# TensorE without products of the identity ahead of and behind the first transposes of x

**Trace summary.** How to read it: one execution, slowest core, us unless ns; L and a number is a source line. 1 busy time by engine, 2 the same in 40 slices (tenths; PEclk the granted TensorE clock), 3 DMA queues, 4 the chain that set the end, 5 groups by cost and what they waited for, 6 DMA issues and landing times.

```text
span 380.0 us, 5775 instructions
## 1 busy us (share of the span) xinstructions
PE 372.0 (98%) x1892; PEld 277.3 (73%) x1903; DVE 233.9 (62%) x499; ACT 215.0 (57%) x346; POOL 214.1 (56%) x156
## 2 busy tenths in 40 slices
PE   6999999999999999999999999999999999999996
PEld 6998877898878898778997778888664444444454
DVE  4774674444762532544113625488899998899785
ACT  3545555325582438696557764586547654654653
POOL 3759899790799964699935790002222442442221
DMA  7955778856587771765675687677123465545432
GB/s 219 365 215 183 271 260 243 275 182 220 165 271 263 237 246 58 224 233 191 223 240 213 208 301 254 210 241 250 20 46 73 81 102 124 95 100 125 94 94 85
DMA packets 44414, 71.23 MB, mean 187 GB/s; under 512 B 27364, under 2 KB 27620, under 8 KB 44132
## 3 DMA queue, kind: packets, MB, share of 16 engines
q1 hardware_dynamic: 42212, 66.99, 57.7%
q10 hardware_dynamic: 2176, 3.90, 2.8%
HBM read 57.38 MB, written 7.34 MB: 170 GB/s over the span
## 4 chain that ended last, share of the span: by engine, by line
PE 84%; POOL 7%; DVE 4%; DMA 2%; ACT 2%; issue 1%; POOLq 0%
PE bank L1322 69%; PE bank L1598 7%; POOL kT_lo L469 2%; POOL v_lo L485 2%; PE bank L1335 2%; PE bank L1358 2%; DMA kraw<-ctxT 2%; PE bank L1440 1%; PE bank L1421 1%; POOL kT_hi L467 1%; DMA xb<-x 1%; POOL v_hi L483 1%; PE bank L1662 1%; DVE wv_lo L964 1%; ACT hid L829 0%
## 5 line engine op out<-in xcount | busy, mean ns | idle before, releaser
L1322 PE MATMUL bank<-ffn_ternary,xqT 128*128 128x512 bf16 (+1 forms) x330 | 68.5, 361 | 0.3
L1322 PEld LDWEIGHTS bank<-ffn_ternary,xqT 128*128 128x128 bf16 x336 | 32.6, 98 | 35.2 <-issue 1.0
L485 POOL TENSOR_TENSOR v_lo<-vraw,v_hi 125x1536 fp32r<-125x1536 f32 x16 | 56.3, 3517 | 1.3
L520 POOL TENSOR_SCALAR hq<-hid 128x768 bf16<-128x768 f32 (+1 forms) x26 | 19.9, 779 | 58.3 <-ACT hid L829 58.3
L469 POOL TENSOR_TENSOR kT_lo<-kraw,kT_hi 128x1500 fp32r<-128x1500 f32 x16 | 50.2, 3136 | 1.3
L823 ACT ACTIVATE hid<-bank,xdq 128x512 f32<-128x512 f32 (+1 forms) x42 | 26.8, 648 | 38.9 <-PE bank L1322 38.4
L467 POOL TENSOR_SCALAR kT_hi<-kraw 128x1500 fp32r<-128x1500 f32 x16 | 23.2, 1449 | 27.5 <-PE bank L1322 26.1
L984 DVE TENSOR_TENSOR v_self_lo<-bank,v_self_hi 128x512 fp32r<-128x512 f32 (+6 forms) x28 | 17.9, 679 | 25.6 <-ACT v_self_hi L593 25.6
L509 POOL TENSOR_SCALAR xc<-xc,xmul 128x512 f32<-128x512 f32 x14 | 9.8, 697 | 40.3 <-DVE xmul L1178 40.3
L1598 PE MATMUL bank<-ffn_ternary_down,hqT 128*128 128x512 bf16 x138 | 32.2, 379 | 0.3
L483 POOL TENSOR_SCALAR v_hi<-vraw 125x1536 fp32r<-125x1536 f32 x16 | 23.8, 1490 | 15.0 <-PE bank L1322 7.7
(11 more groups left out here) (173 smaller groups left out, 926.6 us busy)
## 6 DMA issues: line engine op xcount, KB each, us to landing
ffn_raw<-wffn SPq DMA_DIRECT2D x24, 704.0 KB, 5.0
vraw<-ctx SPq DMA_DIRECT2D x16, 768.0 KB, 4.5
kraw<-ctxT SPq DMA_DIRECT2D x16, 750.0 KB, 5.4
o_dram<-ob ACTq DMA_DIRECT2D x16, 224.0 KB, 4.3
ot<-o_dram SPq DMA_DIRECT2D x14, 256.0 KB, 2.9
x<-x SPq DMA_DIRECT2D x7, 512.0 KB, 5.0
out<-yb SPq DMA_DIRECT2D x13, 256.0 KB, 2.4
xb<-x SPq DMA_DIRECT2D x13, 224.0 KB, 4.8
```

The source lines that it names most:

```text
L485: eng.tensor_tensor(vv[LO][0:CK, u, :, :], vraw[0:CK, :, :], fr(vv[HI][0:CK, u, :, :]), ALU.subtract).then_inc(v_split[u], 1)
L520: eng.tensor_scalar(hq[:, u, a], hid[:, u, a], -MAGIC, 1.0, ALU.add, ALU.mult).then_inc(hq_ok[u], 1)
L1322: ins = nc.tensor.matmul(dst, a, b, start=(n == 0), stop=(n == len(pairs) - 1))
```

**Old kernel.**

| what | before |
|---|---|
| time, median of 3 runs | 381.7 us (381.7 to 382.19) |
| profiled execution's own time | 382.01 us |
| its span | 380.0 us |
| PE busy | 372.0 us (98%) |
| DVE busy | 233.9 us (62%) |
| ACT busy | 215.0 us (57%) |
| POOL busy | 214.1 us (56%) |
| chain that ended last, share of PE | 84% |
| granted clock of TensorE, mean | 1.000 |

**Computes.**

```python
xn = _layernorm(x)
q = einsum('bsd,ed->bse', xn, wq)
k = concat([ctx, einsum('bsd,ed->bse', xn, wk)]); v = concat([ctx, einsum('bsd,ed->bse', xn, wv)])
out = softmax(q @ k.T * scale) @ v @ wo.T
x = x + tanh(g_xattn) * out
x = x + tanh(g_ffn) * ffn(_layernorm(x))      # ternary weights, 8-bit activations
```

**Change tried.**

`keep_clock`, both its calls and its constant are taken out. Nothing else differs.

```diff
-WARM = (32, 8)
...
-            def keep_clock(n):
-                for _ in range(n):
-                    nc.tensor.matmul(AV_BANK[:, 0:P], identb[:, :], identb[:, :], start=True, stop=True)
-
...
             pe.wait_ge(consts, 11)
-            keep_clock(WARM[0])
             transpose_x(0, 0)
             transpose_x(0, 1)
-            keep_clock(WARM[1])
             first_q(0, 0)
             first_q(0, 1)
             first_q(1, 0)
```

**Effect.** New time over old: 1.0044, so close to no change.

The kernel takes 383.38 us (median of 12 runs, 382.41 to 385.01) where the kernel before takes 381.7 us (12 runs, 381.17 to 382.25). The ratio is 1.0044, with a 95% interval of 1.0035 to 1.0053. The profiled execution took 383.69 us, with a span of 381.6 us (before: 380.0). In the later comparisons a few executions, of the kernel before as well, took 385.6 to 388.9 us, 3 us or more above all others; the medians given there include them, and the ratios leave most of them out.

What follows compares the result with a forecast made beforehand. TensorE was taken to bound the kernel, busy for 98% of the span. A later faster level leaves 1.2 us undone, less 0.2 us for freed products and small waits: about +1.0 us, 382.7 us, range 381.3 to 383.6 us.

Steps and rivals of the forecast that it cites:

- The rate was read rightly from durations: First ten microseconds: TensorE reaches its faster level at about 10.1 us, shown by query products taking 1.20, then 0.61 us.
- The mis-sized term: Start of TensorE's query products: faster level at 12.5 instead of 10.1 us, leaving 1.2 us of work undone.
- The carried-over number: The 3.4 us from the first transposes' start (6.73) to the faster level, assumed again after 9.11 us.
- The products were in nobody's way: Eight products behind the first transposes, from 8.28 us: removing them frees 0.2 us at most before the query products.
- The small waits on the splits of the weights: Query products at the start: these waits and the freed products together take 0.2 us off the loss.
- The delay is kept, as forecast: TensorE carries the chain of waits at the start and is busy 98% of the span, so a delay is mostly kept.
- The way to end not slower: Start: transposes and first query products alone raise the rate at 10.1 us; time 381.6 us; chance within 0.2%: 0.41.

**Why the prediction was right in its direction and short in its size.**

- **Main cause.** Without the identity products TensorE reaches its fast level (2.4 GHz, 224 columns in 0.11 us) 3.5 us later in the profiled executions: in the group of four query products that starts at 13.59 us instead of the one at 10.11 us. Until then a product of 224 columns takes 0.21 us, which is the lower level (1.2 GHz). The groups fall behind by 1.83 us (0.06 us of it from a later start of the products), 0.17 us is taken back by small waits, and the remaining 1.66 us stand in the time: 383.38 against 381.7 us in the medians, 383.69 against 382.01 in the two profiled executions. With all 40 products left in their places but cut to 2 by 2 outputs the kernel lost the same (383.21 against 381.57 us, ratio 1.005, interval 1.0033 to 1.0067), so it is the array's work that is missing and not the instructions.

- **The rate was read rightly from durations.** The prediction took the fast level from the durations of like groups (four query products in 1.20 and then in 0.61 us) although the profile prints a granted clock of 1.00 in every stretch. Its 0.11 us for 224 columns is the distance from one product to the next (0.45 us for four), which its rows did not show, and the 1.02 us of its later transposes hold a wait (0.93 us without); the level stands all the same. The profile after prints 1.00 as well, over four groups that are 0.85 us apart instead of 0.45. The Trainium skill ("TensorE: Matmul & The Clock Gate", section "What's actually happening") says that the slow level is the default and that work releases it; the traces agree, with 0.21 us for 224 columns at first and 0.11 us later.

- **The mis-sized term was how late the level comes.** Before, the fast level came 3.4 us behind the start of the first transposes. The prediction let it come as long behind the start of the query products, at 12.5 us, put the loss at 1.2 us and took 0.2 us off: +1.0 us. It came at about 13.6 us, 4.4 us behind the start of the query products; five groups of four more than before ran slow in whole or in part, and the loss to the rate was 1.77 us (1.83 less 0.06). With the later start of 0.06 us and 0.17 us given back that is +1.66 us. The carried-over number did not hold: in seven profiled executions, with and without the products, the fast level came anywhere from before 6.52 us to 13.59 us. That is why 382.7 us was forecast and 383.38 us measured. Why it came at 13.6 and not at 12.5 us is not shown.

- **The products were in nobody's way.** The prediction gave up to 0.2 us back for the eight products behind the transposes. Nothing came back: the first query products started at 9.18 us, against 9.11 before, because the copy of the transposed x sets them and the transposes themselves started 0.10 us later (6.83 against 6.73 us). The small waits on the splits of the weights, which shared that term, gave back about half of the 0.17 us; the other half was a wait of the second transposes for the normalised x of the second two batches (until 14.19 us before).

- **The delay is kept, as forecast.** The query products of the second two batches start 1.66 us later, a piece of the last attention group 1.63 us, the last products 1.60 us. With all products kept and 30 more added to hold TensorE up by 1.66 us the median rose by 1.54 us (383.32 against 381.78 us). In seven profiled executions the time from the start of the second two batches' query products to the end was 362.9 to 363.5 us, while that start itself moved by 1.76 us.

- **The way to end not slower did not occur.** It was that transposes and query products raise the level at 10.1 us by themselves. In the profiled execution they raised it, but at about 13.6 us, and all twelve runs of the changed kernel (382.41 us and up) lie above all twelve of the kernel before (382.25 us and down).

- **Open.** With only the 32 products ahead the kernel took 382.63 us (ratio 1.0019, 0.9986 to 1.0053), with only the eight behind 382.27 us (1.0015, 0.9998 to 1.0032). Both medians lie between before and after; how the loss divides is not settled. One trace of each cannot settle it: the fast level came in the group at 13.32 us with the 32 alone and at 10.96 us with the eight alone, but also at 11.61 us with the 40 products cut to 2 by 2, whose median loss was that of having none. With 40 products ahead instead of 32 (381.72 against 381.78 us, ratio 0.9996, 0.9962 to 1.003) a gain is neither shown nor excluded.

**What to carry to other kernels.**

Work of no use, in a place where TensorE would be idle, can be worth its instructions: judge it not by what it computes or occupies but by the durations of the products behind it, since the profile's granted clock may print 1.00 at either level. Price it as the number of products that run at half rate times what each loses, less the waits that the delay fills. Bringing the fast level forward paid here only up to the next wait: with eight more products ahead it came before 6.52 us in the profiled execution, but TensorE then waited for VectorE's low halves of the weights and its later products started only 0.10 us earlier; a gain in the time is not shown.

**What the runs showed of the hardware beyond that.**

- The moment of the fast level differs between executions. With all 40 products in front of it it came in the group at 10.11 us in one. In another, of a kernel that differs only behind 11 us, it was there by 7.72 us. In the latter x was normalised 0.40 us earlier (transposes at 6.33 against 6.73 us), so the idle time ahead of them was 0.44 instead of 0.84 us; whether that or chance made the difference was not tried. The Trainium skill ("TensorE: Matmul & The Clock Gate", section "What's actually happening") gives half a microsecond either way for the scatter of this moment; these two lie over 2 us apart, with idle time between the products in both. The times show a scatter too: with the 32 products alone ten runs spread over 2.76 us (381.13 to 383.89).
- Transposes of float32 gain from the fast level too: eight of 112 columns took 1.73 us at 6.83 and 0.93 us at 15.58 us, in the same execution.
